# An RK4 recurrence on one core: q for the clip comes from a ScalarE copy, and VectorE's loop turns behind the high sum

**Trace summary.** The page is one execution under the profiler, slowest core; times in us unless marked ns, Lnnn a source line. Parts: engine busy times, 40 slices in busy tenths (PEclk is TensorE's granted clock), DMA queues, the critical chain, the costliest instruction groups (busy, mean ns, idle before and its releaser), DMA issues.

```text
span 6687.3 us, 725576 instructions
## 1 busy us (share of the span) xinstructions
PE 6639.7 (99%) x327680; PEld 6342.8 (95%) x327680; DVE 5595.2 (84%) x34326; ACT 1498.7 (22%) x10772; POOL 1202.6 (18%) x3588
## 2 busy tenths in 40 slices
PE   8999999999999999999999999999999999999999
PEld 7999999999999999999999999999999999999999
DVE  7888888888888888888888888888888888888888
ACT  2222222222222222222222222222222222222222
POOL 1111111111111111111111111111111111111111
PEclk9999999999999999999999999999999999999999
DMA  0000000000000000000000000000000000000000
GB/s 31 5 5 6 5 5 5 6 5 5 5 5 6 5 5 5 5 6 5 5 5 6 5 5 5 5 6 5 5 5 6 5 5 5 5 6 5 5 5 5
DMA packets 39463, 37.90 MB, mean 6 GB/s; under 512 B 4640, under 2 KB 37408, under 8 KB 39456
## 3 DMA queue, kind: packets, MB, share of 16 engines
q1 hardware_dynamic: 39456, 37.80, 1.8%
HBM read 21.01 MB, written 16.78 MB: 6 GB/s over the span
## 4 chain that ended last, share of the span: by engine, by line
PE 99%; issue 0%; DVE 0%; SPq 0%; DMA 0%; POOLq 0%; POOL 0%
PE lanes L182 58%; PE lanes L191 41%; DMA bias_col<-in_L_cond_bias 0%; DVE parts L335 0%; DVE left L332 0%; SPq L159 0%; SPq L160 0%; SPq L157 0%; POOLq L52 0%; POOL last_force L298 0%; DVE p L399 0%; DVE p L327 0%; DVE turned L369 0%; DVE bias_wide L324 0%
## 5 line engine op out<-in xcount | busy, mean ns | idle before, releaser
L182 PE MATMUL lanes<-whole,act_words 128*8 128x128 f32 x131072 | 4340.1, 273 | 40.9 <-DVE parts L335 27.4
L182 PEld LDWEIGHTS lanes<-whole,act_words 128*8 128x8 f32 x131072 | 3231.3, 89 | 337.1 <-ACT act_words L247 124.4
L191 PE MATMUL lanes<-parts,act_words 128*24 128x128 bf16 x196608 | 3500.5, 219 | 2.7 <-issue 2.7
L191 PEld LDWEIGHTS lanes<-parts,act_words 128*24 128x24 bf16 x196608 | 3202.5, 93 | 3.3 <-issue 3.1
L369 DVE STREAM_TRANSPOSE turned<-lanes 128x128 f32<-128x128 f32 x4096 | 1288.7, 315 | 102.4 <-PE lanes L182 4.1
L341 DVE TENSOR_TENSOR act_words<-act_words 128x32 f32<-128x32 f32 x4097 | 843.8, 206 | 424.6 <-ACT act_words L247 134.9
L247 ACT ACTIVATE act_words<-q_end_low 128x32 f32<-128x32 f32 x2048 | 403.5, 197 | 3220.7 <-DVE q_end_low L387 3220.7
L395 DVE SCALAR_TENSOR_TENSOR m<-p,Q 128x64 f32<-128x64 f32 x2048 | 532.1, 260 | 383.6 <-ACT Q L250 383.6
L247 ACT ACTIVATE act_words<-q_end_high 128x32 f32<-128x32 f32 x2048 | 403.9, 197 | 1884.5 <-DVE q_end_high L387 1884.5
L347 DVE TENSOR_TENSOR act_words<-act_words 128x32 f32<-128x32 f32 x4097 | 749.4, 183 | 0.0
L375 DVE TENSOR_REDUCE current<-turned 128x32 f32<-128x96 f32 x2048 | 538.1, 263 | 0.0
(11 more groups left out here) (36 smaller groups left out, 2824.1 us busy)
## 6 DMA issues: line engine op xcount, KB each, us to landing
x_in<-in_x SPq DMA_DIRECT2D x128, 128.0 KB, 2.1
out<-x_out SPq DMA_DIRECT2D x128, 128.0 KB, 1.7
whole<-in_L_cond_coupling SPq DMA_DIRECT2D x8, 256.0 KB, 5.8
rows<-in_L_cond_coupling SPq DMA_DIRECT2D x8, 256.0 KB, 5.8
Q<-in_cond SPq DMA_DIRECT2D x1, 32.0 KB, 1.7
bias_col<-in_L_cond_bias SPq DMA_DIRECT2D x1, 4.0 KB, 6.5
```

Of the source, the lines that this page charges most:

```text
L182: mm = eng.matmul(lanes[0][j * LANES:j * LANES + B, 0:PER * LANES], act_words[s % 2][:, k, 0, :], whole[:, k, j, :, :].rearrange("p c i -> ...
L191: mm = eng.matmul(lanes[1][j * LANES:j * LANES + PARTS * B, 0:PER * LANES], held, parts[w][:, k, j, :, :].rearrange("p c i -> p (c i)"), s ...
```

**Timings so far.**

| what | value |
|---|---|
| median of 3 runs | 6690.58 us (6689.01 to 6690.66) |
| the profiled execution's own time | 6689.07 us |
| its span | 6687.3 us |
| TensorE matmul, weight load | 6639.7 us (99%), 6342.8 us (95%) |
| VectorE busy | 5595.2 us (84%) |
| ScalarE, GpSimd busy | 1498.7 us (22%), 1202.6 us (18%) |
| granted TensorE clock | 1.0 |
| ScalarE copy of a half to `Q` (L250), mean of one | 180 ns |
| ScalarE tanh of a high half (L247), mean of one | 197 ns |

**Reference program.**

```python
DT, EPSILON, ALPHA, BETA, CLAMP = 0.01, 0.08, 0.7, 0.8, 20.0
# x: (8, 512, 1024) f32, cond: (8, 1024), coupling: (1024, 1024), bias: (1024,)
def _derivative(q, p, drive, coupling, bias):
    dq = q - q ** 3 / 3.0 - p + drive + jnp.tanh(q) @ coupling.T + bias
    dp = EPSILON * (q + ALPHA - BETA * p)
    return (dq, dp)
# scan over 512 steps from q = p = cond; in each step four derivatives (RK4):
q_next = jnp.clip(q + DT / 6.0 * (dq1 + 2 * dq2 + 2 * dq3 + dq4), -CLAMP, CLAMP)
p_next = jnp.clip(p + DT / 6.0 * (dp1 + 2 * dp2 + 2 * dp3 + dp4), -CLAMP, CLAMP)
# output: x + q after each step
```

**Change tried.** The second sums into `U` on VectorE are gone. After the two tanh of stage 3, ScalarE copies the unclipped q from PSUM to `U`, a half each. The clip of `U` to `Q0` moves from the end of VectorE's loop body into the next step, behind `make_rest(1, 0)`, so the loop turns right behind the high sum; the first step is taken ahead of the loop, and one clip follows it. At the step's start the order is now last, end, cubic, m, base instead of cubic, end, last, base, m. At the step's end the transpose of the high half stands ahead of the clip of p.

```diff
@@ ScalarE, after each tanh
+                        kept = U if s == 3 else Q[after]
+                        eng.copy(of_group(kept, g), end_of(g)).then_inc(q_kept[s], 1)
                         if s < 3:
-                            eng.copy(of_group(Q[after], g), end_of(g)).then_inc(q_kept[s], 1)
                             eng.activation(of_group(square[after], g), end_of(g), ACT.Square)\
                                .then_inc(square_ready[after], 1)
@@ VectorE, add_lanes
-                if s == 3:
-
-                    eng.scalar_tensor_tensor(of_group(U, g), current_of(g), AHEAD[s],
-                                             of_group(base[s], g), ALU.mult, ALU.add).then_inc(u_ready, 1)
+
+            def clip_q(step, halves):
+                eng.wait_ge(q_kept[3], halves)
+
+                eng.wait_ge(out_made, step)
+                eng.tensor_scalar(Q[0][:, :, :], U[:, :, :], -CLAMP, CLAMP,
+                                  ALU.max, ALU.min).then_inc(q_clipped, 1)
@@ VectorE, start of a step
                 make_rest(1, 0, step)
-                make_cubic(0, step, halves)
+                if not first:
+                    clip_q(count(t), count(t * 2))
                 eng.wait_ge(force_ready, step)
                 eng.wait_ge(q_clipped, step)
+                make_last(1, 0, step)
                 make_end(ends[0], force, 0.5 * DT, Q[0], ends_ready[0])
-                make_last(1, 0, step)
-                make_base(0, step)
+                make_cubic(0, step, halves)
                 eng.wait_ge(p0_ready, step)
                 make_m(m0, p0, Q[0], m0_ready)
+                make_base(0, step)
@@ VectorE, end of a step
                 make_rest(0, 0, after)
+                take_lanes(1, 3, step)
                 eng.wait_ge(p_open_ready, step)
                 eng.tensor_scalar(p0[:, :, :], p_open[:, :, :], -CLAMP - SHIFT, CLAMP - SHIFT,
                                   ALU.max, ALU.min).then_inc(p0_ready, 1)
-                take_lanes(1, 3, step)
                 make_last(0, 0, after)
                 sum_parts(3, after)
                 add_lanes(1, 3, step, after)
-                eng.wait_ge(u_ready, halves)
-
-                eng.wait_ge(out_made, step)
-                eng.tensor_scalar(Q[0][:, :, :], U[:, :, :], -CLAMP, CLAMP,
-                                  ALU.max, ALU.min).then_inc(q_clipped, 1)
+
+            make_rest(0, 0, 1)
+            make_last(0, 0, 1)
+            take_step(0, True)
+
+            with eng.Fori(1, T) as t:
+                take_step(t, False)
+            clip_q(T, 2 * T)
```

More of the change, by code:

```diff
@@ L125, in build @@
         q_clipped = sem("q_clipped")
-        q_kept, u_ready = by_stage("q_kept"), sem("u_ready")
+        q_kept = by_stage("q_kept")
         forced_ready, force_ready = sem("forced_ready"), sem("force_ready")
@@ L400, in step_p, with count, take_step @@
                                          ALU.mult, ALU.add).then_inc(ready, 1)
[L402 to L409, removed]
+            def count(value):
+                return value if isinstance(value, int) else eng.snap(value)
+            def take_step(t, first):
+                step = count(t + 1)
+                after = count(t + 2)
+                halves = count(t * 2 + 2)
                 make_rest(1, 0, step)
-                make_cubic(0, step, halves)
+                if not first:
+                    clip_q(count(t), count(t * 2))
                 eng.wait_ge(force_ready, step)
                 eng.wait_ge(q_clipped, step)
+                make_last(1, 0, step)
                 make_end(ends[0], force, 0.5 * DT, Q[0], ends_ready[0])
-                make_last(1, 0, step)
-                make_base(0, step)
+                make_cubic(0, step, halves)
                 eng.wait_ge(p0_ready, step)
                 make_m(m0, p0, Q[0], m0_ready)
+                make_base(0, step)
                 take_lanes(0, 0, step)
```

**Estimate beforehand.** The loop between TensorE and its helpers was taken to bound the kernel, not VectorE. Mostly vanishing late steps gave about 7 us of 9, other steps and the transpose move nothing: 6684 us, range 6674 to 6699.

**Outcome.** Change in run time: +0.53%.

The changed kernel takes 6727.1 us (median of 6 runs, 6724.57 to 6728.03) against 6691.09 us before (6 runs, 6689.01 to 6691.83). The ratio is 1.0053, with a 95% interval of 1.0043 to 1.0063. The forecast of 6684 us, with a range up to 6699, missed.

What follows compares the result with a forecast made beforehand.

Steps and rivals of the forecast that it cites:

- the loop of f32 block, transpose, low sum and tanh: Between TensorE and its helpers, from a stage's second f32 block to the next stage; claimed to bound the kernel, not VectorE's 84%.
- the most to be had is 9 us: First transpose of a step: 125 late steps, each 0.07 us late, give back at most 9 us.
- the clip would start near 0.10 us behind the f32 block, cubic follow its square, and the transpose be possible at 1.02: Step's start: clip near 3308.0, cubic about 3308.5, transpose possible about 3308.92, 0.10 us before TensorE allows it.
- the late steps mostly vanish and the other steps gain nothing: Start of the steps: punctual transposes in most late steps give about 7 us of 9; the other steps give nothing.
- The rival that was named: Step's start: chain copy, clip, square, cubic stretches 0.17 us beside GpSimd's addition of x; about 6720 us; chance 0.14.
- the late step: The step near 3319: transpose 1.19 us after the f32 block's start, VectorE late by 0.07 us.
- moving the high half's transpose ahead of the clip of p is worth zero: Step's end: the move only permutes work in front of the reduction, counted as zero.

**Why the prediction was wrong.**

The main cause: GpSimd's addition of x to the clipped q holds up one VectorE operation with two SBUF inputs at the start of each step. In three steps of four it is the second remainder of the tanh, by 0.17 us (0.36 us shown, 0.19 without it), and in the fourth `ends`, by 0.13 us. VectorE has no gap between there and the first stage's transpose, and the transpose starts 1.206 us behind the stage's second f32 block on the average, in place of 1.125. With the addition moved to a place behind m, and nothing else touched, the changed kernel took 6683.55 us and not 6727.1. That makes good the 36 us that were lost, and puts it 6.1 us below the kernel before that was run beside it (6689.61 us), near the 6.6 us that were forecast. With the addition made twice in the kernel before, that kernel took 6770.85 us against 6690.26, without a change on VectorE.

Point by point:

- That the loop of f32 block, transpose, low sum and tanh bounds the kernel, and VectorE's total does not: right. VectorE was 45.7 us less busy and the kernel 36 us slower; the loss is the 36.0 us that the f32 weight load idles more.
- That the most to be had is 9 us, from the quarter of the steps whose transpose was late: right in size, as the addition left out of the kernel before gave 6682.96 us against 6689.61, 6.7 us less, and no late transpose. Its cause was not seen: the addition comes 0.07 us later in every fourth step and holds up the first remainder by about 0.06 us.
- That the clip would start near 0.10 us behind the f32 block, cubic follow its square, and the transpose be possible at 1.02: the clip starts at 0.11, and with the addition out of the way VectorE could start the transpose at 1.05, 0.07 us early. So this sum was right to 0.03 us, but for VectorE and ScalarE alone.
- That the late steps mostly vanish and the other steps gain nothing, for 6684 us: this step failed. The sum for 6684 us moved the clip, and it did move by 0.29 us (from 0.18 us ahead of the f32 block to 0.11 behind it), but the sum put at nothing that GpSimd's addition follows the clip at 0.27 to 0.28 us (0.34 in every fourth step) wherever that goes. Before, the turn of VectorE's loop, 0.46 us from the clip to the next operation, lay over the addition. With the turn moved ahead of the clip, the next operation is ready at 0.29 us, 0.01 us behind the addition. In place of a quarter of the steps late by about 0.06 us, all were late, by 0.08 us on the average (1.206 us against 1.125).
- The rival that was named, an addition of x that stretches the chain by 0.17 us and a time of about 6720 us: in the addition, the size of the stretch and the time this is what happened, 7 us short in its price. But it put the stretch on the chain of copy, clip, square and cubic; held up were the second remainder and, in every fourth step, `ends`, while the chain itself was unchanged. It got a chance of 0.14, where the trace of before could have given it most of the weight. The addition's start relative to the clip stood there in GpSimd's row (0.27 us), and the stretch in VectorE's: 0.26 us for a first remainder in the late step, and 0.38 in place of 0.22 us for m in the third stage, 0.02 us behind a GpSimd subtraction.
- That moving the high half's transpose ahead of the clip of p is worth zero: no run took it alone. With the addition of x left out of both kernels, they took 6682.17 us (changed) and 6682.96, so that all parts of the change but the collision come to 0.8 us together.

With the second sums put back on VectorE, and the rest of the change kept, the kernel took 6736.31 us, still with the second remainder at 0.36 us. So the ScalarE copy is not the cause. What the timelines show is the new order of turn, clip and remainder, with the addition on top of the remainder; no run put the turn alone back.

**What to carry to other kernels.**

When an operation moves, move everything that it releases on other engines too, and lay the new start of each over the critical engine's new timeline: here a GpSimd addition that had been hidden under a loop turn came down on a VectorE operation with two SBUF inputs, held it up by 0.17 us in three steps of four, and cost 36 us. A gap on the critical engine may be what keeps a neighbour out of the way, so ask what runs in it before closing it. Where the result of such an operation is not needed soon, make it wait for a signal behind which the critical engine does work that it doesn't disturb, as here a transpose out of PSUM. One wait more took the changed kernel from 6727.1 to 6683.55 us.

**What the runs showed of the hardware that was not expected.**

- The block is shorter than the GpSimd row: VectorE goes on about 0.19 us after the shown start of an addition that shows 0.32 us. Two additions in a row start 0.28 us apart. The Trainium skill, page "Perfetto Trace Analysis", section "GPSIMD Engine Instruction", advises to time GpSimd by start-to-start spacing rather than by the shown span; the 0.28 against 0.32 us agrees.
- It goes both ways. With two additions in a row, in 253 of 496 steps `cubic` passes at its 0.22 us and GpSimd waits: the second addition then shows 0.41 us, and its mean is 367 ns against 321 for the addition of x in the other kernels. The shown starts don't tell who wins: the addition starts 0.01 to 0.02 us ahead of `cubic` in these steps and in the others alike.
- The transpose, which reads PSUM, and the reduction, which has one SBUF input, pass. Where the addition is moved behind m, the transpose starts 0.02 us ahead of it and shows 0.32 us, as elsewhere. In the kernel before, the reduction at the step's end starts 0.10 us behind GpSimd's operation for `force` and takes 0.26 us, as elsewhere.
- A collision counts only where the engine has no slack. In the kernel before, `m` of the third stage is held up by 0.16 us in every step beside a GpSimd subtraction, and the stage still takes 3.226 us, as the second does.
- In the changed kernel the addition is again later in every fourth step, starting at 0.45 to 0.50 us behind the f32 block. There the second remainder is free (0.19 us), and `ends` behind it shows 0.35 in place of 0.22: each step has one operation that is held up, only another one.
